# The experts stage: batch b+1 worked on between the steps of batch b, gamma and beta both applied on GpSimd

### What does this kernel compute?

```python
h = y @ proj_w.T + proj_b                 # end of the attention
x = x + _layernorm(h)
xn = _layernorm(_layernorm(x)) * ln_gamma + ln_beta
x_unit = _l2norm(xn, axis=-1)
mu_unit = _l2norm(mu, axis=0)
logits = jnp.einsum('bnd,des->bnes', x_unit * scale, mu_unit)
dispatch = jax.nn.softmax(logits, axis=1)
combine = jax.nn.softmax(logits.reshape(B, N, E * S), axis=-1).reshape(B, N, E, S)
slot_in = jnp.einsum('bnd,bnes->besd', xn, dispatch)
h = jax.nn.gelu(jnp.einsum('besd,edh->besh', slot_in, w1) + b1[None, :, None, :], approximate=False)
slot_out = jnp.einsum('besh,ehd->besd', h, w2) + b2[None, :, None, :]
out = jnp.einsum('besd,bnes->bnd', slot_out, combine)
x = x + _layernorm(out)
```

### What was edited?

Each engine's instruction stream of `block_experts` is written out for the four batches instead of looped. The work of batch b+1 up to its rows XN is placed between the steps of batch b: its projection among the slot-input products, its residual among the experts' steps, its rows beside batch b's combine product; the last normalisation of batch b comes in the logits of batch b+1. For that X has two buffers, the last norm has its own statistics and output buffer, its input goes to D instead of L, and the combine product uses other PSUM banks. VectorE's multiply by gamma goes to GpSimd, which now runs two instructions a tile, and the last residual's addition goes there as well. The weights are waited for in three groups, and Y is loaded in four pieces.

```diff
...
-        X = sb("X", [P, NT, C])
-        X2 = sb("X2", [P, NT, C])
+        X = sb("X", [P, 2, NT, C])
...
+        NO = sb("normed_out", [P, U, C])
+        stats, stats_o = sb("stats", [P, NT, 6]), sb("stats_o", [P, NT, 6])
+        st, st_o = sb("st", [P, 6, NT]), sb("st_o", [P, 6, NT])
...
-        fo_bank = mm_bank + tp_bank
-
-        (weights, filled, prep, mu_psum, mu_root, x_loaded, y_loaded, out_stored) = map(
-            sem, ["weights", "filled", "prep", "mu_psum", "mu_root", "x_loaded", "y_loaded", "out_stored"])
+        fo_bank = si_bank + et_bank
...
+                sp.dma_start(wproj[:, :, :], d["wproj"].rearrange("(k p) n -> p k n", p=P)).then_inc(w_first, 16)
+                sp.dma_start(pb[:, :], d["pb"].partition_broadcast(P)).then_inc(w_first, 16)
+                load_y(0)
+                load_x(0)
+                for dst, src in [(mu[:, :, :], d["mu"].rearrange("(k p) e s -> p k (e s)", p=P)),
                                  (gamma[:, :], d["gamma"].partition_broadcast(P)),
                                  (beta[:, :], d["beta"].partition_broadcast(P)),
-                                 (scale[:, :], d["scale"].partition_broadcast(P)),
-                                 (w1[:, 0, :, :], d["w1"][:, 0:P, :].rearrange("e p h -> p e h")),
+                                 (scale[:, :], d["scale"].partition_broadcast(P))]:
...
-                            pool.wait_ge(xn_b, i + 1)
-                            g.tensor_tensor(col(XN, n), col(XN, n), beta[:, :], ALU.add).then_inc(xn_ready, 1)
...
+                pool.wait_ge(w_rows, 16 * 4)
+
+                def add_beta(b, n):
+                    pool.wait_ge(xn_a, b * NT + n + 1)
+                    g.tensor_tensor(XN[:, n, 0:C], XN[:, n, 0:C], gamma[:, :], ALU.mult).then_inc(xn_b, 1)
+                    pool.wait_ge(xn_b, b * NT + n + 1)
+                    g.tensor_tensor(XN[:, n, 0:C], XN[:, n, 0:C], beta[:, :], ALU.add).then_inc(xn_ready, 1)
+
+                def add_out(b, n):
+                    pool.wait_ge(n2_ready, b * NT + n + 1)
+                    x = X[:, b % 2, n, :]
+                    g.tensor_tensor(x, x, NO[:, n % U, :], ALU.add).then_inc(out_ready, 1)
+
+                for n in range(NT):
+                    add_beta(0, n)
+                for b in range(B):
+                    if b + 1 < B:
+                        for n in range(NT):
+                            add_beta(b + 1, n)
+                    for n in range(NT):
+                        add_out(b, n)
...
-                            v.tensor_tensor(col(XN, n), col(XN, n), gamma[:, :], ALU.mult).then_inc(xn_b, 1)
...
+                def row_stats(b, m):
+                    for n in range(m * U, m * U + U):
+                        dve.wait_ge(xn_ready, b * NT + n + 1)
+                        v.bn_stats(stats[:, n, :], XN[:, n, 0:C]).then_inc(bs_done, 1)
...
+                def combine(b, m):
+                    for n in range(m * U, m * U + U):
+                        dve.wait_ge(fo_psum, b * NT + n + 1)
+                        v.reciprocal(rzo[:, n:n + 1], fo_bank[n % U][:, C:CW]).then_inc(fo_step, 1)
+                    for n in range(m * U, m * U + U):
+                        dve.wait_ge(fo_step, b * NT + n + 1)
+                        v.tensor_scalar(D[:, n, :], fo_bank[n % U][:, 0:C], rzo[:, n:n + 1], None,
+                                        ALU.mult).then_inc(fo_ready, 1)
+                    for n in range(m * U, m * U + U):
+                        dve.wait_ge(fo_ready, b * NT + n + 1)
+                        v.bn_stats(stats_o[:, n, :], D[:, n, :]).then_inc(bso_done, 1)
...
+                dve.wait_ge(w_first, 16 * 2)
+                for m in range(NM):
+                    project(0, m)
+                dve.wait_ge(bs_done, NT)
+                variance(stats, st, 0, var_ready)
+                dve.wait_ge(w_rows, 16 * 4)
+                v.tensor_tensor(mu_sq[:, :, :], mu[:, :, :], mu[:, :, :], ALU.mult).then_inc(prep, 1)
+                normal(st, 0, std_ready, rstd_ready)
+                for m in range(NM):
+                    residual(0, m)
+                dve.wait_ge(mu_root, 1)
+                v.tensor_scalar(mu_norm[:, :], mu_norm[:, :], 1e-12, None, ALU.max).then_inc(prep, 1)
+                dve.wait_ge(prep, 2)
+                v.reciprocal(mu_norm[:, :], mu_norm[:, :]).then_inc(prep, 1)
+                dve.wait_ge(prep, 3)
+                v.tensor_tensor(mu[:, :, :], mu[:, :, :], mu_norm[:, :].unsqueeze(1).to_broadcast([P, 2, SLOTS]),
+                                ALU.mult).then_inc(prep, 1)
+                second_norm(0)
+                for m in range(NM):
+                    row_stats(0, m)
+                lengths(0)
+                for b in range(B):
+                    more = b + 1 < B
+                    logits(b)
+                    dispatch(b)
+                    if more:
+                        dve.wait_ge(ec_ready, (b + 1) * NT)
+                        dve.wait_ge(d_sub, (b + 1) * ND)
+                        for m in range(NM):
+                            project(b + 1, m)
+                        dve.wait_ge(bs_done, (3 * b + 4) * NT)
+                        variance(stats, st, 2 * b + 2, var_ready)
+                    slot_inputs(b)
+                    if more:
+                        normal(st, 2 * b + 2, std_ready, rstd_ready)
+                    slot_inputs_turned(b)
+                    if more:
+                        residual(b + 1, 0)
+                    hidden(b)
+                    if more:
+                        residual(b + 1, 1)
+                    slot_outputs(b)
+                    if more:
+                        residual(b + 1, 2)
+                    slot_outputs_turned(b)
+                    if more:
+                        residual(b + 1, 3)
+                        second_norm(b + 1)
+                    for m in range(NM):
+                        combine(b, m)
+                        if more and m:
+                            row_stats(b + 1, m - 1)
+                    last_norm(b)
+                    if more:
+                        row_stats(b + 1, NM - 1)
+                    normal(st_o, b, stdo_ready, rstdo_ready)
+                    if more:
+                        lengths(b + 1)
...
+                def rows(b):
                     act.wait_ge(hn_step, b * HNS + 5)
-                    with act.Fori(0, NT // U) as m:
-                        for u in range(U):
-                            i, n = b * NT + m * U + u, m * U + u
-                            a.activation(col(XN, n), col(X2, n), ACT.Identity, bias=hn[:, 3, bass.ds(n, 1)],
-                                         scale=hn[:, 2, bass.ds(n, 1)]).then_inc(xn_a, 1)
+                    if b:
+                        act.wait_ge(si_psum, b)
+                    for n in range(NT):
+                        a.activation(XN[:, n, 0:C], X[:, b % 2, n, :], ACT.Identity, bias=hn[:, 3, n:n + 1],
+                                     scale=hn[:, 2, n:n + 1]).then_inc(xn_a, 1)
...
+                for n in range(NT):
+                    copy_y(0, n)
+                deviation(0, 0)
+                for m in range(NM):
+                    normalize(0, m)
+                act.wait_ge(mu_psum, 1)
+                a.activation(mu_norm[:, :], si_bank[0][:, 0:SLOTS], ACT.Sqrt).then_inc(mu_root, 1)
+                deviation(0, 1)
+                second_root(0)
+                rows(0)
+                length_root(0)
+                for b in range(B):
+                    more = b + 1 < B
+                    copy_xn(b, 0)
+                    copy_xn(b, 1)
+                    for m in range(NM):
+                        if b:
+                            last_normalize(b - 1, m)
+                        combine_exp(b, m)
+                        if m + 2 < NM:
+                            copy_xn(b, m + 2)
+                    if more:
+                        for n in range(U):
+                            copy_y(b + 1, n)
                     for m in range(ND):
                         act.wait_ge(d_sub, b * ND + m + 1)
                         x = D[:, m * DC:(m + 1) * DC, :]
                         a.activation(x, x, ACT.Exp).then_inc(d_ready, 1)
+                    if more:
+                        for n in range(U, NT):
+                            copy_y(b + 1, n)
+                        deviation(b + 1, 0)
+                        normalize(b + 1, 0)
+                        normalize(b + 1, 1)
                     act.wait_ge(h_ready, b + 1)
                     a.activation(HG[:, :], HT[:, :], ACT.Gelu).then_inc(hg_ready, 1)
-                    root_of_variance(b * 3 + 2)
-                    with act.Fori(0, NT // U) as m:
-                        for u in range(U):
-                            i, n = b * NT + m * U + u, m * U + u
-                            act.wait_ge(out_ready, i + 1)
```

(218 more changed lines are left out.)

286 lines of the change are left out of this document (69 added, 217 removed).

### Where does the old version spend its time?

The page is one execution under the profiler, slowest core; times in us unless marked ns, Lnnn a source line. Parts: engine busy times, 40 slices in busy tenths (PEclk is TensorE's granted clock), DMA queues, the critical chain, the costliest instruction groups (busy, mean ns, idle before and its releaser), DMA issues. The chain is left out here.

```text
span 3730.0 us, 46737 instructions
## 1 busy us (share of the span) xinstructions
PE 2747.3 (74%) x15484; PEld 1188.5 (32%) x15484; DVE 2525.9 (68%) x4471; ACT 2814.6 (75%) x3161; POOL 1978.4 (53%) x1370
## 2 busy tenths in 40 slices
PE   6777688788778888777888787788887636474746
PEld 3444322222222222222222221222222125363635
DVE  7888587877637777853887785478886243636464
ACT  4656589988999888999989899999999932323242
POOL 4555366756766665766766576667667610101010
PEclk9888698898889989888988988889999767676767
DMA  2465600202031120203121020400000040202000
GB/s 86 119 150 130 147 12 18 41 2 39 11 59 26 24 34 2 39 11 64 21 31 27 4 40 9 72 13 20 2 4 5 2 128 1 68 0 67 0 22 23
DMA packets 140243, 146.73 MB, mean 39 GB/s; under 512 B 48912, under 2 KB 118160, under 8 KB 140048
## 3 DMA queue, kind: packets, MB, share of 16 engines
q1 hardware_dynamic: 140048, 144.22, 17.5%
HBM read 91.76 MB, written 52.43 MB: 39 GB/s over the span
## 5 line engine op out<-in xcount | busy, mean ns | idle before, releaser
L1457 DVE TENSOR_REDUCE b_mxp<-b_side 128x1 f32<-128x512 f32 (+3 forms) x1600 | 900.6, 605 | 239.1 <-PE b_side L1177 115.7
L1262 ACT ACTIVATE b_E<-b_score 128x1024 f32<-128x1024 f32 x960 | 845.2, 897 | 177.7 <-PE b_score L1139 101.7
L1329 POOL TENSOR_TENSOR b_EH<-b_A 128x1024 f32<-128x1024 f32 (+3 forms) x320 | 520.7, 1637 | 825.8 <-DVE b_A L1469 825.4
L1344 POOL TENSOR_TENSOR b_A<-b_A,b_M 128x1024 f32<-128x1024 f32 (+3 forms) x320 | 674.1, 2124 | 13.2 <-ACT b_A L1289 13.1
L1469 DVE TENSOR_SCALAR b_A<-b_side 128x512 f32<-128x512 f32 (+1 forms) x640 | 381.5, 632 | 259.2 <-PE b_side L1190 255.6
L1159 PE MATMUL b_out<-b_E,b_V 128*17 128x512 f32 (+3 forms) x3840 | 525.2, 622 | 1.2 <-ACT b_E L1262 1.2
L1430 DVE TENSOR_TENSOR b_A<-b_A,b_EH 128x1024 f32<-128x1024 f32 (+3 forms) x160 | 338.3, 2152 | 98.8 <-ACT b_EH L1270 98.7
L1334 POOL TENSOR_TENSOR b_A<-b_A,b_EH 128x1024 f32<-128x1024 f32 (+3 forms) x160 | 388.4, 2448 | 7.0 <-ACT b_EH L1270 7.0
L1177 PE MATMUL b_side<-b_KS,k_QS 102*128 102x512 bf16 (+3 forms) x800 | 289.2, 382 | 137.1 <-DVE b_mxp L1457 105.2
L1283 ACT ACTIVATE b_A<-b_A,k_eps_dis,k_root 128x1024 f32<-128x1024 f32 (+1 forms) x320 | 351.6, 1153 | 0.0
L1666 POOL TENSOR_TENSOR c_XN<-c_XN,c_beta 128x256 f32 x64 | 50.9, 823 | 561.2 <-DVE c_XN L1738 561.2
(11 more groups left out here) (222 smaller groups left out, 4893.3 us busy)
## 6 DMA issues: line engine op xcount, KB each, us to landing
parts<-a_TS SPq DMA_DIRECT2D x32, 768.0 KB
k_QS<-parts SPq DMA_DIRECT2D x120, 128.0 KB
b_QS<-parts SPq DMA_DIRECT2D x72, 128.0 KB
v_dram<-a_V SPq DMA_DIRECT2D x16, 544.0 KB, 3.0
b_V<-v_dram SPq DMA_DIRECT2D x16, 544.0 KB, 4.7
a_X<-x SPq DMA_DIRECT2D x16, 512.0 KB, 6.7
y_dram<-b_YT SPq DMA_DIRECT2D x64, 128.0 KB, 2.0
c_Y<-y_dram SPq DMA_DIRECT2D x4, 2048.0 KB, 8.3
```

The costliest lines, as they stand in the source:

```text
L1262: a.activation(E[:, n % 2, 2 * half:2 * half + 2, c0:QT], score[half][:, :, c0:QT], ACT.Exp).then_inc(e_ready, 1)
L1329: g_.tensor_tensor(hyp_tile(EH, n, half), x, x, ALU.mult).then_inc(sq_done, 1)
L1344: ins = g_.tensor_tensor(x, x, M[:, hh, c0:QT], ALU.subtract)
L1457: v.tensor_reduce(mxp[:, j * G + h, c:c + 1], src[:, 0:wide], AX_X, ALU.min if g == HYP_G else ALU.max).then_inc(side_free, 1)
```

### How long did it take before?

| what | before |
|---|---|
| median of 3 runs | 3727.34 us (3724.77 to 3731.62) |
| the profiled execution | 3731.85 us |
| its span | 3730.0 us |
| PE busy | 2747.3 us (74%) |
| DVE busy | 2525.9 us (68%) |
| ACT busy | 2814.6 us (75%) |
| POOL busy | 1978.4 us (53%) |

### What was predicted before the run?

The prediction took one batch's chain of steps across engines, 175.3 us, as the bound, not any engine. Three overlaps (78 us) plus the earlier start (20) less exposed costs (17) gave 81 us less: 3646 us, between 3618 and 3674 us.

### Faster or slower?

Run time went down by 3.7%.

| what | before | after |
|---|---|---|
| median of 4 runs | 3726.7 us (3724.77 to 3731.62) | 3588.61 us (3587.85 to 3588.72) |
| the profiled execution's span | 3730.0 us | 3586.8 us |
| granted clock of TensorE over the span | 0.843 | 0.859 |

The ratio is 0.9626, with a 95% interval of 0.9615 to 0.9638: 138 us less, where 81 us were forecast.

A forecast was written before the change was run, and what follows sets the result against it.

The forecast's parts named there:

- three periods: Three overlaps of consecutive batches: 28 us saved less 2 us for queue interference, so 26 us each, 78 us in all.
- the last normalisation: Last norm (11 us) moved into the logits: its 8.1 us of ScalarE lengthen a nearly filled step; 3 us saved.
- the rows: Rows beside the combine product (22 us): GpSimd needs some 28 us where the rows took 19 us; 13 us saved.
- the projection: Projection (24 us) among slot-input products (16 us): TensorE limits, about 19 us come back as its matmuls; 5 us saved.
- a deduction for work that stands in each other's way: In the queues of each overlap: 2 us taken off the 28 us saved, leaving 26 us.
- earlier start: At the start the projection no longer waits out the 28.2 us for all weights; counted as 20 us saved.
- first batch, from VectorE's first addition to `c_cmax`: Exposed costs there: 9 us for the first batch's rows on GpSimd and 3 us for preparing mu.
- from the last `c_cmax` to the end: Exposed cost at the end: 5 us for the last batch's additions on GpSimd.
- The residual and the norm behind it: Residual (12 us) into gaps of the experts' steps; last quarter and layer norm still precede combine product; about 7 us saved.
- The last batch's additions on GpSimd: Additions of the last batch, run on GpSimd: an exposed cost of 5 us.
- the preparation of mu: Preparation of mu, moved behind the first residual: an exposed cost of 3 us.
- The slower outcome: In-order queues lock batches together, GpSimd needs 1.3 us an instruction: period about 185 us, some 3760 us; slower had chance 0.03.

### Why was the prediction wrong?

**What the time depended on.** The main cause of the 138 us is that parts of two batches now share their time: a batch every 133 us in place of one every 175 us, three times over. With the changed code in every other respect but the batches in sequence, the kernel took 3729.9 us against 3588.6 us. The direction and the mechanism were forecast, but the size was not: 3646 us was predicted, with a range of 3618 to 3674 us, and the measured time lies 29 us below that range. Of the 57 us that were missing, 48 lie in the three periods. For each overlap the saving was put too low by 7.7 us in the last normalisation, 3.6 us in the rows, 3.4 us in the projection and 2 us in a deduction for work that stands in each other's way; all four errors point the same way.

| term | forecast, us | measured in the traces, us |
|---|---|---|
| earlier start | -20 | -23.0 (27.3, less 4.3 by which the attention ended sooner in that execution) |
| first batch, from VectorE's first addition to `c_cmax` | +12 | +6.7 (80.8 to 87.6) |
| three periods | -78 | -126.4 (525.2 to 398.7) |
| from the last `c_cmax` to the end | +5 | +3.8 (91.8 to 95.6) |

**The step that failed most.** The prediction said that ScalarE nearly fills the logits step, so that the last normalisation, put there, would lengthen it by most of its 8.1 us, and counted 3 us saved of 11. But in the trace of before ScalarE was busy for only 14.05 of that step's 26.0 us. It waited 1.9 us for TensorE in three groups of four tiles, and the normalisation of four tiles takes 2.1 us. Twelve tiles went into those waits. The last four ran as VectorE had begun the column maximum, and that stretch did not grow either (13.5 us, 14.2 before). The logits step took 25.3 us with the normalisation, and 26.0 us before without it. So all of the 10.0 us that the last norm had taken by itself were saved. With that normalisation alone moved back in front of the logits step the kernel took 3617.0 us, 28 us more, so this one placing is worth 9.4 us a batch. The error was a premise that the trace of before contradicts, and a busy time added to a step's length without a look at the engine's waits inside the step. After the change ScalarE has no wait left in those groups. What more work there would cost was not tried.

**The rows beside the combine product.** The forecast was 28 us for 32 GpSimd instructions of 0.82 us or more, and 13 us saved; the step took 24.8 us and saved 16.6. The 824 ns came from rows in which VectorE multiplied by gamma at the same time. Without that GpSimd took 726 ns, one tile every 1.49 us, 16 of them 23.8 us. The Trainium skill's "GPSIMD Engine Reference", section "Specifications", says that GpSimd shares its SBUF interfaces with VectorE and that VectorE instructions with two SBUF inputs contend with it. The trace agrees: with gamma put back on VectorE, GpSimd's additions of beta took 841 ns in the first batch and 932 ns in the later ones. Moving gamma thus removed a contention that the forecast carried over. Moving it gained nothing in the later batches all the same: with gamma on VectorE the period was 133.1, 132.9 and 133.5 us, since that step is filled by VectorE in the one case (25.2 us busy of 25.5) and held by GpSimd's chain in the other. In the first batch, with no combine product beside the rows, it costs 7.0 us against the changed kernel with gamma on VectorE.

**The projection among the slot inputs.** The forecast was that TensorE limits the joint step and that 19 of the projection's 24 us come back there as its matmuls, beside 16 us of slot inputs: 5 us saved. The joint step took 31.7 us and 8.4 us were saved (24.0 + 16.1 to 31.7). TensorE was indeed the limit, busy for 30.58 of the 31.7 us. Two things made its work there shorter than it had been counted. First, two of the 16 tiles (and the transposes of two more) run in the stretch before, beside the column maximum and the dispatch softmax, where TensorE had idle time: its busy time there grew by 2.3 us (3.39 to 5.65), and the stretch did not grow. Second, the 19 us were read from matmuls that partly ran at the lower clock. Before the change TensorE had stood idle for 10.5 us in the last norm, at a granted clock of 0.50 (1.2 GHz), when the next projection began. These are its rows there, each of the four matmuls of one tile:

```profile
3202.76 2.08 PE L1925 MATMUL c_mm<-c_wproj,c_yT 128*128 128x256 f32 x4 [10.50 <-ACT c_yT L1848]
...
3205.06 1.91 PE L1925 MATMUL c_mm<-c_wproj,c_yT 128*128 128x256 f32 x4
...
3207.19 1.82 PE L1925 MATMUL c_mm<-c_wproj,c_yT 128*128 128x256 f32 x4
...
3209.07 1.03 PE L1925 MATMUL c_mm<-c_wproj,c_yT 128*128 128x256 f32 x4
```

The first four took 2.08 us, those of 6 us later 1.03 us. From start to start the first three tiles took 6.3 us together and each later one 1.08, so the slow beginning cost 3.1 us. Together that is 5.4 us. Against it stand 0.9 us of transposes that the forecast's 19 us left out (TensorE was busy for 19.91 us) and 1.1 us in which TensorE was idle in the joint step; what is left is 3.4 us. The Trainium skill's "TensorE: Matmul & The Clock Gate", section "What's actually happening", names two states of that clock, 1.2 and 2.4 GHz, set by how busy the engine has been; the two durations, a factor of 2.0 apart, agree. The busy share of a step does not tell the clock by itself, though: in the experts' step the granted clock was 0.55 after the change, with TensorE busy for 22.55 of 28.5 us.

**What was right.** The residual and the norm behind it were forecast to save 7 us and saved 6.9 (25.3 + 12.6 + 3.5 to 28.5 + 6.0). The start was forecast 20 us earlier; it was 23.0, and with VectorE waiting for all weights again the kernel took 3609.9 us, 21 us more. The last batch's additions on GpSimd were forecast at 5 us, and the stretch from the last `c_cmax` to the end grew by 3.8. In the first batch GpSimd's rows were forecast at 9 us more and were 5.6 us longer than in the kernel before (19.5 to 25.1), and the preparation of mu, forecast at 3 us, took 2.8; other steps of that batch were 1.7 us shorter together, which was not taken apart. The loss of 2 us a batch that was forecast for work standing in each other's way did not appear: the periods shrank by 42.1 us on average, and the steps account for 42.9 us in the batch that was cut up, without such a loss. The slower outcome that was named, 1.3 us a GpSimd instruction and a period of 185 us, did not come.

**What stays open.** No run changes the clock alone, so its 3.1 us are read from rows at its two levels and not from a run of their own. The kernel with its batches in sequence falls 5 us behind the kernel before. In the two traces its start is 23.2 us earlier, its first batch 8.2 us longer, its three periods 12.2 us longer together and its end 3.5 us longer, which comes to 0.7 us; the rest of the 5 us is not explained. The longer period fits the rows, whose chain on GpSimd is 5.5 us longer, but it was not taken apart further. The move of the last residual's additions from VectorE to GpSimd was never undone by itself, so no run shows what it is worth.

### What carries over to other kernels?

When two batches are to be overlapped, price each moved piece by the idle rows inside the step that receives it: here pieces of 2.1 us, put into waits of 1.9 us, cost nothing. Take durations from rows in which the neighbours do what they will do after the change, since both a shared memory path (824 against 726 ns) and the lower clock (2.08 against 1.03 us) had lengthened the ones used here. And before a piece is moved from one engine to another, ask which of the two then fills the step: gamma on GpSimd left the later periods as they were, and lengthened the first batch.

### What did the runs show of the hardware that was not expected?

VectorE's multiply by gamma (128x256, f32) beside GpSimd's addition of beta took 671 ns in the first batch and 415 ns in the second, in the same run (the changed kernel with gamma on VectorE), while GpSimd's instruction took 841 and 934 ns. Which engine's instructions are longer thus differs between two places in one kernel. In the first batch VectorE alternates groups of four multiplies and four statistics, in the later ones the combine product's instructions stand between them; why the times shift with that was not found out.
